# Loads, hand-overs and weight pieces in the first block of a fused attention and expert kernel

## The diff under test

- The loads and stores of x and out: the host lays each block out as 128 rows of 4x128 floats, so that a partition's part of a block is one run of 2 KB instead of four of 512 B.
- The constants come in two loads. The first has Wq, Wk and four columns (260 columns), the rest has the identity and all else; the key weights and block 0's keys wait only for the first, what follows for the rest and for the float16 constants.
- Block 0's joins go by pieces. The transposes of the normed x start with each batch of four (xn_part), its copy out of PSUM and the energies go by halves in two banks; the attended values go by halves in two banks, and the residual (first_residual) starts after the first half; the transposes of the second norm start batch by batch too.
- In the first part of gate's weights (seven tiles) GpSimd and VectorE split two tiles first and five later, with x2_low and the actor's work between them. The numbers in PARTS_BEFORE count one piece more.
- TensorE: turn_x2(0) comes ahead of keys(3), and on ScalarE turned_x2(0) and x2_high(0, 0) come ahead of it too; gate(0, 0, 0) stands ahead of logits(0) and the transposes of block 1's probabilities, instead of behind them.
- The 14 warm-up matmuls become 12, and the two later ones (WARM_LATER) go.

```diff
-WARM, WARM_LATER = 14, 2
+WARM = 12
...
-PARTS_BEFORE = ((1, 3, 7), (2, 5, 8), (4, 6, 9))
+FIRST_TILES = 2
+PARTS_BEFORE = ((1, 4, 8), (3, 6, 9), (5, 7, 10))
...
 def program(nc, x, x_t, ctx_t, consts, consts16, gate_t, up_t, down_t, out):
-    x_blocks = x.rearrange("(t b p) d -> t p b d", b=BB, p=P)
-    out_blocks = out.rearrange("(t b p) d -> t p b d", b=BB, p=P)
+    x_blocks = x.rearrange("(t p) (b d) -> t p b d", b=BB, p=P)
+    out_blocks = out.rearrange("(t p) (b d) -> t p b d", b=BB, p=P)
     xt_blocks = x_t.rearrange("p (t n) -> t p n", n=NT)
...
+        wq_sb, wk_sb = const(P), const(P)
+        bq_col, bk_col, b1_col, is_actor = (const(1) for _ in range(4))
+        assert start == FIRST_CONSTS
         ident_sb = const(P)
-        wq_sb, wk_sb, wv_t, ar_t = (const(n) for n in (P, P, P, HALF))
-        bq_col, bk_col, b1_col, is_actor = (const(1) for _ in range(4))
+        wv_t, ar_t = const(P), const(HALF)
         logits_sb = const(2 * LOGITS)
...
         squares_ready, p_moved, p_in = sem("squares_ready"), sem("p_moved"), sem("p_in")
+        xn_part, t1_part, xnt_part, o_part, xn2_part = (
+            sem(n) for n in ("xn_part", "t1_part", "xnt_part", "o_part", "xn2_part"))
         first_ready, batch_done, half_ready = sem("first_ready"), sem("batch_done"), sem("half_ready")
...
+        turned_bank, attended_bank = gate_bank[1], gate_bank[0]
         stored = [sem(f"stored{k}") for k in range(2)]
...
-        def weight_part(n):
+        def weight_part(n, lo=0, hi=PART):
             k, c = WEIGHT_PARTS[n]
-            return k, slice(c * PART * P, (c + 1) * PART * P)
+            return k, slice((c * PART + lo) * P, (c * PART + hi) * P)
...
-            def turn_x(n, dst=x0):
+            def turn_first_x():
+                for b in range(BB):
+                    if b < BB - 1:
+                        pe.wait_ge(xn_part, b + 1)
+                    else:
+                        pe.wait_ge(xn_ready, 1)
+                    dst = x0 if b < 2 else turned_bank
+                    last = transpose(dst[:, b * P:(b + 1) * P], xn_nat[:, b, :], ident_sb)
+                    if b == 1:
+                        last.then_inc(t1_part, 1)
+                last.then_inc(t1_done, 1)
+            def turn_x(n, dst):
                 pe.wait_ge(xn_ready, n + 1)
...
             def energies(n, dst=x0):
-                pe.wait_ge(xnt_ready, n + 1)
+                if isinstance(n, int) and n == 0:
+                    pe.wait_ge(xnt_part, 1)
+                else:
+                    pe.wait_ge(xnt_ready, n + 1)
                 pe.wait_ge(kt_ready, n + 1)
...
                 for b in range(BB):
+                    if isinstance(n, int) and n == 0 and b == 2:
+                        pe.wait_ge(xnt_ready, 1)
                     last = mm(dst[:, b * CTX:(b + 1) * CTX], xn_t[:, b * P:(b + 1) * P],
...
                     pe.wait_ge(v_ready, values_made(n))
+                by_half = isinstance(n, int) and n == 0
                 for b in range(BB):
-                    last = mm(dst[:, b * P:(b + 1) * P], probs_t[:, b * P:(b + 1) * P],
+                    half = attended_bank if by_half and b >= 2 else dst
+                    last = mm(half[:, b * P:(b + 1) * P], probs_t[:, b * P:(b + 1) * P],
                               values_of(n)[:, b * P:(b + 1) * P], start=True, stop=True)
+                    if by_half and b == 1:
+                        last.then_inc(o_part, 1)
                 last.then_inc(o_done, 1)
...
             def turn_x2(n):
-                pe.wait_ge(xn2_ready, n + 1)
                 if n == 0:
...
                 for b in range(BB):
+                    if n == 0 and b < BB - 1:
+                        pe.wait_ge(xn2_part, b + 1)
+                    elif b in (0, BB - 1):
+                        pe.wait_ge(xn2_ready, n + 1)
                     last = transpose(x1[:, b * P:(b + 1) * P], xn2_nat[:, b, :], ident_sb)
...
                     pe.wait_ge(w_lo_done, PARTS_BEFORE[0][j // PART])
+                if isinstance(t, int) and t == 0 and j == FIRST_TILES:
+                    pe.wait_ge(w_lo_done, PARTS_BEFORE[0][0] + 1)
                 wait(pe, silu_ready, n - G_BANKS + 1)
...
             pe.wait_ge(consts_in, 16)
-            pe.wait_ge(consts16_in, 16)
             key_weights()
             keys(0, 0)
-            turn_x(0)
+            pe.wait_ge(rest_in, 16)
+            pe.wait_ge(consts16_in, 16)
+            turn_first_x()
             keys(1, 1, up_bank[1])
...
             weights_spread(0, 0, 2)
+            turn_x2(0)
             pe.wait_ge(kt_ready, 3)
             keys(3, 1, gate_bank[1])
-            turn_x2(0)
-            for _ in range(WARM_LATER):
-                mm(up_bank[0][:], xn_hi[1][:, 0:P], xn_hi[1][:], start=True, stop=True)
             actor_router(0)
...
             keys(4, 0, up_bank[0])
+            gate(0, 0, 0)
             logits(0)
             probs_transposes(1, up_bank[1])
-            gate(0, 0, 0)
             pe.wait_ge(v_raw_ready, 1)
...
-            def turned_x(n, src=x0):
+            def turned_first_x():
+                act.wait_ge(t1_part, 1)
+                af(xn_t[:, 0:2 * P], x0[:, 0:2 * P], ACT.Identity, bias=ones_col[:]).then_inc(xnt_part, 1)
+                act.wait_ge(t1_done, 1)
+                af(xn_t[:, 2 * P:], turned_bank[:, 2 * P:], ACT.Identity, bias=ones_col[:]).then_inc(xnt_ready, 1)
+            def turned_x(n, src):
                 act.wait_ge(t1_done, n + 1)
...
-            act.dma_start(consts_sb[:], consts).then_inc(consts_in, 16)
+            act.dma_start(consts_sb[:, 0:FIRST_CONSTS], consts[:, 0:FIRST_CONSTS]).then_inc(consts_in, 16)
+            act.dma_start(consts_sb[:, FIRST_CONSTS:], consts[:, FIRST_CONSTS:]).then_inc(rest_in, 16)
             act.dma_start(consts16_sb[:], consts16).then_inc(consts16_in, 16)
...
             act.wait_ge(key_ready, 2)
+            act.wait_ge(rest_in, 16)
             act.wait_ge(setup_dve, 4)
...
             keys(0)
-            turned_x(0)
+            turned_first_x()
             keys(1, up_bank[1])
...
             values(2, up_bank[2])
-            keys(3, gate_bank[1])
             turned_x2(0)
             x2_high(0, 0)
+            keys(3, gate_bank[1])
             actor(0)
...
-            def weight_high(n):
-                k, cols = weight_part(n)
+            def weight_high(n, lo, hi):
+                k, cols = weight_part(n, lo, hi)
                 pool.wait_ge(w_mul_ready, 1)
-                g.tensor_tensor(w_hi[k][:, cols], raw[k][:, cols], w_mul[:, k:k + 1].broadcast_to([P, PART * P]),
+                g.tensor_tensor(w_hi[k][:, cols], raw[k][:, cols], w_mul[:, k:k + 1].broadcast_to([P, (hi - lo) * P]),
                                 ALU.mult).then_inc(w_hi_done[n], 1)
...
             rstd_1(1, 1)
+            pool.wait_ge(rest_in, 16)
             rstd_2(0)
-            weight_high(0)
+            weight_high(0, 0, FIRST_TILES)
             x2_low(0, 0)
+            weight_high(0, FIRST_TILES, PART)
             route_probs(0)
...
-            def weight_low(n):
-                k, cols = weight_part(n)
-                dve.wait_ge(w_hi_done[n], 1)
+            def weight_low(n, lo=0, hi=PART):
+                k, cols = weight_part(n, lo, hi)
+                dve.wait_ge(w_hi_done[n], 2 if lo else 1)
                 v.scalar_tensor_tensor(w_lo[k][:, cols], raw[k][:, cols], w_mul[:, k:k + 1], w_hi[k][:, cols],
...
                                            ALU.subtract, ALU.mult)
+                    if b < BB - 1:
+                        last.then_inc(xn_part, 1)
                 last.then_inc(xn_ready, 1)
...
                                            ALU.subtract, ALU.mult)
+                    if b < BB - 1:
+                        last.then_inc(xn2_part, 1)
                 last.then_inc(xn2_ready, 1)
...
+            def first_residual():
+                dve.wait_ge(o_part, 1)
+                dve.wait_ge(inv_ready, 1)
+                for b in range(BB):
+                    if b == 2:
+                        dve.wait_ge(o_done, 1)
+                    src = x0 if b < 2 else attended_bank
+                    last = v.scalar_tensor_tensor(x2_all[:, 0, b, :], src[:, b * P:(b + 1) * P], inv_sum[:, b:b + 1],
+                                                  x_in[0][:, b, :], ALU.mult, ALU.add)
+                last.then_inc(x2_ready, 1)
...
             v.tensor_tensor(b1_root[:], b1_col, sq_scale[:], ALU.mult).then_inc(setup_dve, 1)
+            dve.wait_ge(rest_in, 16)
             v.tensor_scalar(bound[:], tri_sb, -TINY, TINY, ALU.mult, ALU.add)
...
             weight_magnitude(2)
-            residual(0, 0, 0, BB)
+            first_residual()
             stats_2_waits(0)
...
             row_below(1)
+            weight_low(0, 0, FIRST_TILES)
             actor_arg(0)
...
             actor_gelu(0)
-            weight_low(0)
+            weight_low(0, FIRST_TILES, PART)
             router_less(0)
...
```

(18 more changed lines are left out.)

## The program it belongs to

```python
def _layernorm(x, eps=1e-05):          # over the last axis
    m = jnp.mean(x, axis=-1, keepdims=True)
    v = jnp.var(x, axis=-1, keepdims=True)
    return (x - m) / jnp.sqrt(v + eps)

# x (64, 128, 128), ctx_1024 (64, 120, 128), all float32
def attention(q, kv):                  # one head, width 128
    qp, kp, vp = q @ Wq.T + bq, kv @ Wk.T + bk, kv @ Wv.T + bv
    weights = softmax(einsum('bqk,bsk->bqs', qp, kp) / sqrt(128))
    return einsum('bqs,bsv->bqv', weights, vp)

def ffn(h):                            # 8 experts of 336 hidden units, MAX_K 6, actor width 50
    probs = softmax(h @ router_w.T)
    a_h = gelu(h @ actor_w1.T + actor_b1)
    sampled_k = argmax(clip(a_h @ actor_w2.T + actor_b2, -30, 30)) + 1
    rank = argsort(argsort(-probs))
    scores = where(rank < sampled_k[..., None], probs, 0.0)
    return sum(scores[..., e:e + 1] * ((silu(h @ gate_w[e].T) * (h @ up_w[e].T)) @ down_w[e].T)
               for e in range(8))

x = x + attention(_layernorm(x), ctx_1024)
x = x + ffn(_layernorm(x))
```

## The kernel as it stood

| | us |
|---|---|
| median of 3 runs | 756.88 |
| lowest, highest | 756.65, 757.69 |
| the profiled execution, its own time | 756.7 |
| its span in the trace | 754.9 |
| PE busy in the span | 741.9 (98%) |
| DVE, ACT, POOL busy | 646.1, 550.7, 578.1 |

### Its profile

How to read it: one execution, slowest core, us unless ns; L and a number is a source line. 1 busy time by engine, 2 the same in 40 slices (tenths; PEclk the granted TensorE clock), 3 DMA queues, 4 the chain that set the end, 5 groups by cost and what they waited for, 6 DMA issues and landing times.

```text
span 754.9 us, 13835 instructions
## 1 busy us (share of the span) xinstructions
PE 741.9 (98%) x3725; PEld 364.6 (48%) x3725; DVE 646.1 (86%) x1394; ACT 550.7 (73%) x977; POOL 578.1 (77%) x619
## 2 busy tenths in 40 slices
PE   7999999999999999999999999999999999999998
PEld 4544454444545445454544545445454544444445
DVE  6899888897888889888898988889888897978877
ACT  5998787777767776877767777776877767777664
POOL 2587978879786886968689696886968688696863
PEclk9999999999999999999999999999999999999999
DMA  9110222304023141322313133141322322120111
GB/s 347 51 37 15 45 54 35 79 12 87 16 69 79 33 99 42 82 55 48 90 40 83 41 70 78 30 97 46 77 55 57 83 28 56 28 56 15 28 30 29
DMA packets 119287, 45.40 MB, mean 60 GB/s; under 512 B 86856, under 2 KB 113096, under 8 KB 119240
## 3 DMA queue, kind: packets, MB, share of 16 engines
q1 hardware_dynamic: 118952, 44.39, 25.0%
q10 hardware_dynamic: 288, 0.48, 0.2%
HBM read 26.46 MB, written 10.78 MB: 49 GB/s over the span
## 4 chain that ended last, share of the span: by engine, by line
PE 79%; DVE 7%; issue 6%; POOL 6%; ACT 1%; DMA 1%; POOLq 0%; SPq 0%; DVEq 0%; ACTq 0%
PE bank L595 24%; PE bank L597 24%; PE bank L596 24%; POOL weighted L1160 3%; DVE bank L1497 2%; PE bank L510 2%; PE bank L485 2%; PE bank L591 1%; DVE hid_lo L1503 1%; PE bank L496 1%; PE bank L554 1%; DMA x_in<-in_x 1%; PE bank L573 1%; DVE x_all L1377 1%; POOL v_early L1102 0%
## 5 line engine op out<-in xcount | busy, mean ns | idle before, releaser
L1160 POOL TENSOR_TENSOR weighted<-silu,score_bc 128x512 f32<-128x512 f32 x336 | 432.2, 1301 | 119.0 <-ACT silu L926 114.8
L920 ACT ACTIVATE hid_hi<-bank 128x512 f16<-128x512 f32 x336 | 200.7, 597 | 170.9 <-DVE bank L1497 168.2
L1497 DVE SCALAR_TENSOR_TENSOR bank<-bank,h_scale,weighted 128x512 f32<-128x512 f32 x336 | 252.7, 752 | 70.6 <-PE bank L597 39.5
L926 ACT ACTIVATE silu<-bank,silu_scale 128x512 f32<-128x512 f32 x336 | 230.7, 687 | 13.9 <-PE bank L597 13.6
L1503 DVE TENSOR_TENSOR hid_lo<-bank,hid_hi 128x512 f16<-128x512 f32 x336 | 227.8, 678 | 3.0 <-ACT hid_hi L920 2.2
L595 PE MATMUL bank<-xn_lo,up_hi 128*128 128x512 f16 x336 | 127.5, 380 | 2.7 <-DVE hid_lo L1503 2.5
L595 PE MATMUL bank<-xn_lo,gate_hi 128*128 128x512 f16 x336 | 127.5, 380 | 0.5 <-ACT silu L926 0.5
L597 PE MATMUL bank<-xn_hi,up_hi 128*128 128x512 f16 x336 | 127.3, 379 | 0.0
L596 PE MATMUL bank<-xn_hi,up_lo 128*128 128x512 f16 x336 | 127.3, 379 | 0.0
L597 PE MATMUL bank<-xn_hi,gate_hi 128*128 128x512 f16 x336 | 127.3, 379 | 0.0
L596 PE MATMUL bank<-xn_hi,gate_lo 128*128 128x512 f16 x336 | 127.3, 379 | 0.0
(11 more groups left out here) (197 smaller groups left out, 799.0 us busy)
## 6 DMA issues: line engine op xcount, KB each, us to landing
x_in<-in_x SPq DMA_DIRECT2D x16, 256.0 KB, 2.8
y_kept<-y_sb SPq DMA_DIRECT2D x60, 64.0 KB, 2.6
y_tok<-y_kept SPq DMA_DIRECT2D x15, 256.0 KB, 2.8
out<-out_sb SPq DMA_DIRECT2D x15, 256.0 KB, 2.4
xt_in<-in_x_t SPq DMA_DIRECT2D x14, 256.0 KB, 2.6
row_bc<-row_kept SPq DMA_DIRECT2D x14, 256.0 KB, 3.6
ctx_in<-in_ctx_t SPq DMA_DIRECT2D x14, 240.0 KB, 2.8
p_kept<-y_sb SPq DMA_DIRECT2D x10, 256.0 KB, 2.0
```

What stands on the lines that cost most here:

```text
L920: af(hid_hi[j % HRING][:], up_bank[j % U_BANKS][:], ACT.Copy).then_inc(hid_hi_ready, 1)
L926: af(silu[j % RING][:], gate_bank[(par + j) % G_BANKS][:], ACT.Silu, scale=silu_scale[:])\
L1160: g.tensor_tensor(weighted[j % RING][:], silu[j % RING][:], score_bc[par][:], ALU.mult)\
L1497: v.scalar_tensor_tensor(up_bank[j % U_BANKS][:], up_bank[j % U_BANKS][:], h_scale[:], weighted[j % RING][:], ALU.mult, ALU.mult).then_inc ...
```

## Measured

The edit hardly moved the run time (-0.35%).

| | before | after |
|---|---|---|
| median of 6 runs, us | 756.86 | 754.34 |
| lowest, highest, us | 756.49, 757.69 | 753.78, 754.98 |
| the profiled execution, its own time | 756.7 | 754.58 |
| its span | 754.9 | 752.8 |

The ratio after to before is 0.9965, with a 95% interval of 0.9955 to 0.9975: faster by 0.35%, 2.5 us. The predicted 755.4 us is 1.1 us too high, and the predicted range holds the time.

A forecast was written before the change was run, and what follows sets the result against it. The prediction took TensorE to bound the kernel past the front, so only an earlier hand-over by the front pays. Its terms summed to 1.5 us gained, giving 755.4 us, range 753.9 to 756.9.

The forecast's parts named there:

- four small edits: Residual by halves 0.2 us, two gate weight tiles moved ahead 0.3, first gate ahead of the logits 0.1, last store 0.2.
- The bound: Past the front: TensorE bounds the kernel and nothing there changes; only how much earlier the front hands over counts.
- The load of x: Head of the front: 0.28 MB of constants out of block 0's way, worth up to 0.9 us, counted as 0.7.
- Transposes and energies by pieces: Block 0's front: bring little, since VectorE is in the weight magnitudes until 12.35 us; no size given.
- The residual by halves: Front: can start about 0.5 us earlier than 16.84 us, but ScalarE is full behind it; counted as 0.2 us more.
- Two weight tiles ahead of the route maximum: Behind the gelu: the whole gate_lo piece of 1.14 us delays the route maximum by about 0.3; moving two tiles gains 0.3.
- The first gate ahead of the logits: TensorE in the front: mostly moves idle time, which waits for the scores at 31.5 us anyway; 0.1 us.
- The dropped warm-ups: TensorE's warm-up matmuls in the front: those dropped lie in idle time; no gain counted.
- The last store: End of the kernel: storing in longer runs gains 0.2 us.
- The strongest way to the other side: Front: fewer warm-ups lower TensorE's clock, work takes about 2 us more, time 757.8 us or above; slower given 0.09.

## Looking back

### Why the prediction was right, and where its sum was wrong

**The main cause of the measured 2.5 us is that the front's first input, x of block 0, lands 1.3 to 1.45 us earlier. An order on ScalarE and TensorE is worth another 0.4 us at the first silu.** The rest, about 0.7 us, is not accounted for by the front. In the two traces x landed at 3.71 us instead of 5.16, and the first silu started 1.82 us earlier (27.61 against 29.43). With the loads alone changed, and 12 warm-up matmuls ahead of the key weights, x landed at 3.71 us, the first silu started 1.41 us and the last silu 1.70 us earlier, and the time was 0.9976 of the kernel before, 1.8 us less. With block 3's keys put back ahead of block 0's second norm the changed kernel needed 24.31 us from landing to first silu, instead of 23.90. The two make 1.86 us at the first silu, and 1.82 were measured.

The sum came out near the measured time partly by luck. Of its 1.5 us, 0.7 were for the load, which brought about twice as much, and the order of block 3's keys was left out; the other 0.8 us were for four small edits, of which 0.1 us was found. The misses have opposite signs.

- *The bound.* That TensorE bounds the kernel past the front, so that only an earlier front pays, was right: its busy time hardly moved (741.9 to 741.4 us), and the lead of the first silu, 1.82 us, still stood at 1.80 us 120 us into the trace. That nothing changes behind the front was not quite so: see the last paragraph of this part.
- *The load of x, counted at 0.7 us.* Right in mechanism, and mis-sized, which is the step that made the sum too small: 1.45 us in the two traces, 1.3 as a mean over six kernels with both load changes. The prediction priced the 0.28 MB of constants that no longer stand in the way (up to 0.9 us, taken as 0.7) and gave the runs of 2 KB nothing. Putting the runs of 512 B back made x land at 4.52 us, putting the constants back in one load at 4.58 us, against a mean of 3.87: each half is worth about 0.65 to 0.7 us, from single executions, and the runs are the missing term. The Trainium skill, in "DMA: Bandwidth & Descriptors", section "Specifications", has 512 B as the least size at which a transfer runs at line rate. By that rule runs of 512 B would have lost nothing to runs of 2 KB. Here the 256 KB of x, beside a load of constants, landed 0.65 us after the mean and 0.39 us after the latest of six, with a gap in the traffic that may be a part of it; without the split of the constants the difference was 0.58 us (5.16 against 4.58). So the measurements decide against the rule for this place, and the size stays rough.
- *Transposes and energies by pieces bring little.* Right: with the old order of block 3's keys, and all pieces in place, the first silu came 24.31 us after the landing, and 24.27 us in the kernel before. They do shorten TensorE's part: from the start of block 0's keys to the end of its energies 3.39 us instead of 3.61, and in the kernel before the row maxima waited for the weight magnitudes anyway, as the prediction said. In the changed kernel, where the warm-ups ended at 6.51 us, 0.83 us after the key weights' operand, they probably kept about 0.2 us from being lost (an estimate: energies ready at 10.97 us instead of 10.76, where the row maxima started at 10.80).
- *The residual by halves, 0.2 us more.* It did start 0.46 us earlier than the landing alone gives (1.91 against 1.45 us), but the next piece of ScalarE's queue, the value copy of block 2, was 1.45 us early: worth nothing by itself.
- *The order of block 0's second norm and block 3's keys.* The prediction left it out, and it was worth 0.41 us at the first silu. With the old order put back the last silu nevertheless came 739.04 us after the landing, against 739.14 us in the changed kernel, so that it pays at the end is not shown. ScalarE was full there, 7.34 of 7.6 us, so moving a copy of 0.66 us behind the chain of the actor was to be counted, by the same reasoning that the prediction used elsewhere. It was tried only with the pieces in place; what it brings without them was not tried.
- *Two weight tiles ahead of the route maximum, 0.3 us.* The route maximum started 0.26 us earlier than the rest (2.08 us, from 27.44 to 25.36), and the next step, an exponential on ScalarE, only 1.83 us (from 27.90 to 26.07): ScalarE was in its own split of the up weights, which ran from 25.14 to 26.18 us. A wait was exchanged for another, and the term was nothing. This is read from the two traces; no run put these two tiles back alone.
- *The first gate ahead of the logits only moves idle time, 0.1 us.* Right, and even less: with the gate put back behind them the first silu came 23.88 us after the landing instead of 23.90, and the time was 0.9967 of the kernel before, against 0.9965.
- *The dropped warm-ups lie in idle time.* True of the kernel before, where they ended at 6.29 us and the key weights' operand came at 7.16 us. With x 1.0 us earlier the operand was there at 6.11 us, while 14 warm-ups ran until 7.49 us in one execution, and the first silu gained 0.20 us instead of about 1.0. It depends on the execution and on the pieces behind it: with 14 warm-ups in the changed kernel they ended at 6.53 us, and nothing was lost (0.9956). What the two cut warm-ups give the median is open.
- *The last store, 0.2 us.* From its issue to the end of the trace it went from 2.29 to 2.21 us (752.61 to 754.9, 750.59 to 752.8): 0.1.
- *The strongest way to the other side, a clock that falls in the front.* It did not come. The granted clock of every stretch stayed at 1.00, but it reads so even while the warm-ups go at the slow pace, so the durations have to show it: the first keys of block 0 took 1.04 us in both kernels, the four transposes behind them 0.60 us, before 0.62, and the first gate's three matmuls started 0.21 or 0.22 us apart in both, though the two warm-ups in the middle were gone. Its 757.8 us does not come out of the sum either: 756.9 less 1.5 and with 2 us more is 757.4, and no row gives the 2 us.

Between the first silu and the end the lead grew by another 0.2 us in the traces. Two waits account for what happened on the way. Near 130 us an up product waited 0.64 us instead of 0.24, and the lead fell by 0.39 us. In the other seven kernels this wait was 0 to 0.68 us, and without a pattern, so each execution seems to draw it. Near 220 us a wait of 0.40 us for the low half of the hidden rows is gone, and a later wait for a DMA fell from 0.44 to 0.38. First the kernel before, then the changed one:

```profile
219.67 0.39 PE L595 MATMUL bank<-xn_lo,up_hi 128*128 128x512 f16 x1 [0.40 <-DVE hid_lo L1503]
```

```profile
217.85 0.39 PE L631 MATMUL bank<-xn_lo,up_hi 128*128 128x512 f16 x1
```

This one has a pattern. The kernel before and the two with only the loads changed have it, at 0.39 to 0.41 us, and none of the six kernels with the rest of the change has it; at this place their silus gain 0.3 to 0.7 us on the kernel before, and those of the two loads-only kernels nothing. So a part of the change behind the loads has a hand in it; which one, and by what way, is open. The medians differ by 2.5 us and the profiled executions by 2.1: the one of the kernel before was 0.2 us under its median, the one of the changed kernel 0.2 us over, both inside the scatter of their executions.

### What to carry to other kernels

In a kernel with one busy engine and a serial front, read when the first input lands and compare everything behind it from there: of the small edits here, only the load itself (the runs and what stands beside it) and one order on a full engine moved the first silu, and only the load's part is shown to reach the end. Price both what stands ahead of the first load and the length of its runs. When a front is made earlier, look again at what filled the gap ahead of it, warm-up matmuls above all: in the changed kernel they, and no longer x, head the chain. And when an edit shortens one wait, look for the engine that is next in the chain.

### What was unexpected of the hardware

How long the warm-ups take differs between single executions of kernels that start TensorE in the same way. 14 matmuls of 128x512 took 4.96 us in the kernel before, 5.20 in the changed kernel with 14, and 6.16 with the loads alone; 12 took 5.18 in the changed kernel and 4.61 in the loads-only one, and 4.41 to 5.30 in the four other kernels with 12. The starts of their weight loads show two paces. In the loads-only kernel with 14 they are 0.43 us apart to the end, the pace of the 1.2 GHz level (512 columns in 0.427 us); of 2.4 GHz it is 0.21 us, the pace of the same matmuls in the tiles later (0.215 us from start to start). The granted clock of the profile's stretches reads 1.00 all the time, so the pace had to be read from the starts:

```profile
5.15 0.15 PEld L732 LDWEIGHTS bank<-xn_hi 128*128 128x128 f16 x1 [0.28 <-issue]
5.58 0.15 PEld L732 LDWEIGHTS bank<-xn_hi 128*128 128x128 f16 x1 [0.28 <-issue]
6.00 0.15 PEld L732 LDWEIGHTS bank<-xn_hi 128*128 128x128 f16 x1 [0.27 <-issue]
```

The Trainium skill, in "TensorE: Matmul & The Clock Gate", section "What's actually happening", says that the number of cold matmuls varies from run to run of the same kernel. These traces agree, as far as three kernels with the same fourteen matmuls show it: the pace changed within the fourteen in two of them, and not at all in the third.
